# Stage one of an attention and experts kernel written out without its loop over pairs of batches

### What does this kernel compute?

```python
mod = (_silu(L0_c) @ L0_wmod).reshape(L0_c.shape[0], 6, 1, -1)
sa, ca, ga, sb, cb, gb = (mod[:, 0], ..., mod[:, 5])
ga = (2 * (ga >= 0) - 1) * jnp.maximum(jnp.abs(ga), 0.25)
gb = (2 * (gb >= 0) - 1) * jnp.maximum(jnp.abs(gb), 0.25)
h = _layernorm(x, axis=-1) * (1 + ca) + sa
x = x + ga * _L0_attn_ref(h, w_qkv, b_qkv, w_o, b_o)     # softmax(q k^T / 4) v, 16 heads
h = _layernorm(x, axis=-1) * (1 + cb) + sb
# experts: w = top-p (0.9) of softmax(h @ router_w.T)
#          out += (silu(h @ gate_w[e].T) * (h @ up_w[e].T)) @ down_w[e].T * w[:, e], 8 experts, I = 512
x = x + gb * _L0_ffn_ref(h, router_w, gate_w, up_w, down_w)
```

### What does the change do?

`run_stage_one` writes out all its iterations, n = -1 to 19, on all five engines. The loop and its register go; the call no longer passes the engine. Nothing in the bodies is edited.

```diff
@@ -298,14 +298,9 @@
 
             return (c, slot - 3) if slot >= 3 else (c.at(-1), slot + 5)
 
-        def run_stage_one(engine, iteration):
-
-            for n in range(-1, 6):
-                iteration(Batch(n // 2, n % 2))
-            with engine.Fori(3, (B - 2) // 2) as half:
-                iteration(Batch(half, 0))
-                iteration(Batch(half, 1))
-            for n in range(B - 2, B + 4):
+        def run_stage_one(iteration):
+
+            for n in range(-1, B + 4):
                 iteration(Batch(n // 2, n % 2))
 
         def run_first_late(step):
...
-            run_stage_one(sp, iteration)
+            run_stage_one(iteration)
...
-            run_stage_one(pool, iteration)
+            run_stage_one(iteration)
...
-            run_stage_one(act, iteration)
+            run_stage_one(iteration)
...
-            run_stage_one(dve, iteration)
+            run_stage_one(iteration)
...
-            run_stage_one(pe, iteration)
+            run_stage_one(iteration)
```

### What does the profiler show before the change?

One profiled execution on the slowest core, in us unless ns is written; L12 is line 12 of the kernel. 1 busy time (PEld: TensorE's weight loads), 2 busy tenths in 40 slices (PEclk: granted clock), 3 DMA queues, 4 the chain that ended last, 5 costly groups with the idle time before them and its releaser, 6 DMA issues. The chain is left out here.

```text
span 1356.8 us, 29404 instructions
## 1 busy us (share of the span) xinstructions
PE 1264.6 (93%) x9884; PEld 807.4 (60%) x9884; DVE 1006.3 (74%) x1862; ACT 685.1 (50%) x1312; POOL 631.8 (47%) x706
## 2 busy tenths in 40 slices
PE   5778999999999999888999899999999999999997
PEld 3336666666666666665656466656656556665665
DVE  4668777777777777555455777988787788879888
ACT  3466666666666666544334443543443444344442
POOL 3245555555555554455265234335323433535776
PEclk9679999999999999999999999999999999999999
DMA  6342222222222232001000100010010003000132
GB/s 193 95 108 67 67 68 64 63 66 66 66 65 60 58 107 60 21 9 48 0 1 1 47 1 1 1 48 2 1 35 16 1 2 109 1 1 24 44 90 94
DMA packets 81974, 63.49 MB, mean 47 GB/s; under 512 B 7328, under 2 KB 76864, under 8 KB 81728
## 3 DMA queue, kind: packets, MB, share of 16 engines
q1 hardware_dynamic: 81856, 61.95, 16.2%
HBM read 44.99 MB, written 16.81 MB: 46 GB/s over the span
## 5 line engine op out<-in xcount | busy, mean ns | idle before, releaser
L1561 PE MATMUL bank<-h2h,gu_h 128*128 (+2 forms) x640 | 188.9, 295 | 17.0 <-DVE hf_e L1211 15.3
L1232 DVE TENSOR_REDUCE mx<-bank 128x4 f32<-128x1024 f32 x128 | 155.8, 1218 | 45.4 <-PE bank L1611 44.5
L1561 PE MATMUL bank<-h2h,gu_l 128*128 (+2 forms) x640 | 188.0, 294 | 0.0
L1561 PE MATMUL bank<-h2l,gu_h 128*128 (+2 forms) x640 | 188.0, 294 | 0.0
L715 POOL TENSOR_TENSOR kst<-q,qst 128x512 f16<-128x512 f32 x80 | 92.8, 1160 | 199.3 <-ACT qst L1013 196.5
L795 ACT ACTIVATE prob<-bank 128x1024 f32<-128x1024 f32 x128 | 130.4, 1019 | 101.0 <-PE bank L1627 100.8
L1929 PE MATMUL bank<-dn_h,qst 128*128 128x256 f16 x640 | 175.8, 275 | 2.9 <-POOL kst L715 2.8
L1929 PE MATMUL bank<-dn_h,kst 128*128 128x256 f16 x640 | 175.6, 274 | 0.0
L1929 PE MATMUL bank<-dn_l,qst 128*128 128x256 f16 x640 | 175.6, 274 | 0.0
L563 POOL TENSOR_TENSOR hid_el<-hf_e,hid_eh 128x256 f16<-128x256 f32 x128 | 86.5, 676 | 150.5 <-ACT hid_eh L785 148.6
L715 POOL TENSOR_TENSOR kst<-hT,qst 128x512 f16<-128x512 f32 x80 | 93.7, 1172 | 119.3 <-ACT qst L1013 119.2
(11 more groups left out here) (233 smaller groups left out, 3286.2 us busy)
## 6 DMA issues: line engine op xcount, KB each, us to landing
qst<-q_scratch SPq DMA_DIRECT2D x96, 64.0 KB, 2.9
kst<-k_scratch SPq DMA_DIRECT2D x96, 64.0 KB, 3.1
xa<-in_x SPq DMA_DIRECT2D x16, 256.0 KB, 2.8
staged<-in_gate_t SPq DMA_DIRECT2D x8, 512.0 KB, 4.2
staged<-in_up_t SPq DMA_DIRECT2D x8, 512.0 KB, 5.0
staged<-in_down_t SPq DMA_DIRECT2D x8, 512.0 KB, 5.9
xr<-in_x SPq DMA_DIRECT2D x16, 256.0 KB, 2.7
residual<-xr SPq DMA_DIRECT2D x16, 256.0 KB, 2.2
```

The source lines that it names most:

```text
L1232: dve.tensor_reduce(mx[:, :, odd, col:col + 2].rearrange("p t i -> p i t"), bank[:, 0:2, :].rearrange("p i (t s) -> p i t s", t=TT), AX.X, ...
L1561: mm = pe.matmul(dst, w, a, start=(i == 0), stop=(i == len(terms) - 1))
```

### How long did it take before?

| | |
|---|---|
| time, median of 3 runs | 1351.98 us (1350.56 to 1352.66) |
| the profiled execution | 1358.58 us, span 1356.8 us, 29404 instructions |
| TensorE matmul (PE) | 1264.6 us, 93% of the span |
| VectorE (DVE) | 1006.3 us, 74% |
| ScalarE (ACT) | 685.1 us, 50% |
| GpSimd (POOL) | 631.8 us, 47% |
| instruction queues (q8, q14) | 70 and 48 packets, 1.15 and 0.39 MB |

### Faster or slower?

The edit hardly moved the run time (-0.4%).

The kernel takes 1346.91 us (median of 7 runs, 1345.99 to 1348.38) against 1351.98 us before (median of 7 runs of the same session). The ratio is 0.996, with a 95% interval of 0.9944 to 0.9976: 5.1 us less by the medians, 3.2 to 7.6 us less by the interval. The profiled execution took 1348.38 us with a span of 1346.6 us.

What follows compares the result with a forecast made beforehand. The prediction took TensorE to set the pace, busy 33.15 of 35.20 us a batch. From 1351.98 us it took 6.3 us saved and added 1 us for late code: about 1346.7 us, range 1344.0 to 1350.5.

Steps and rivals of the forecast that it cites:

- The size: Stage one's loop: eight batches fall from 281.0 to 275.2 us, some 0.5 us more from the lead-in batch; about 6.3 us.
- its allowance for gaps: Six more written-out bodies may bring one or two TensorE gaps that no engine explains; 1 us taken off the saving.
- The price of the longer program: Written-out code in stage one: one or two more TensorE gaps, taken for code that came late, 1 us.
- The rival: Each of six added bodies brings a 1.9 us gap, 11.4 us against 6.3; time 1357 us; slower given chance 0.05.
- The cause: Loop batches: sequencers work out register-held addresses ahead of matmuls and waits, 0.8 us a batch; written-out code needs none.
- the reading: The 0.8 us a loop batch is sequencers' work on register-held addresses, saved on the path as TensorE ends last.

### Why was the prediction right, and where its reading was wrong?

The time was forecast at 1346.7 us and came to 1346.9, from 1352.0; it was to be faster, and is.

**The size, right.** The forecast read the price of the loop from the one kernel that had both forms: 35.19 us for a batch in it and 34.40 for one written out, from one matmul of TensorE that comes once per batch, the marker, to the next. Written out, each of the former loop's batches takes 34.40 us but for one of 35.0. Eight batches went from 280.9 to 275.9 us, where the forecast was a saving of 5.8 us ahead of its allowance for gaps, and the batch that leads into them gave another 0.5 us (34.90 to 34.40 us). These 5.5 us agree with the 5.1 us of the medians (3.2 to 7.6 by the interval); the interval is too wide to judge the forecast's tenths. This sum holds whichever engine pays the 0.8 us, so it didn't need the cause that was given for it.

**The price of the longer program, nearly right.** One to two gaps of TensorE that no engine explains were feared, at 1 us in the sum. There is one, of 0.6 us. In four other kernels with TensorE's stage written out a gap of 0.6 to 1.1 us stands in the same batch, and none stands there in the three in which TensorE kept its loop. One of these three, that with GpSimd's subtraction cut short, has a gap of 0.9 us earlier, in a part that is written out in all the kernels. That it is code that came late fits this, but wasn't shown. The rival, six gaps of 1.9 us and a slower kernel, fell.

**The cause, wrong.** The 0.8 us a batch were put down to addresses held in registers, which the engines' sequencers work out ahead of the matmuls and waits of a batch. That register work does cost, but not by standing ahead of TensorE's matmuls: TensorE issues them at the same distance in both forms (0.11 us), and writing out TensorE alone gained nothing in the eight batches: 282.2 us for them, against 280.9. The main cause is a chain that begins at ScalarE and passes over GpSimd and VectorE. In the loop ScalarE has some 44 register instructions a batch, and between its activations they make the high half of q (a copy to 16 bits) late, 29.6 us behind the batch's marker against 29.0. GpSimd's subtraction of 1.16 us that follows runs at a later time and so stands in the way of VectorE for longer: the sum of the norm's statistics waits for its end and takes 0.83 to 0.86 us in place of 0.44. VectorE's product `hf_e` (gate times up) comes late behind that, and TensorE starts the next gate and up matmuls 0.5 us later (0.86 us in place of 0.36 behind the start of the last matmul). With the loop left on ScalarE alone a batch took 34.99 us against 34.41 written out whole, so ScalarE's loop is 0.58 of the 0.78 us. Written out on ScalarE alone, the kernel lost this wait in all eight batches, which took 276.9 us, 4.0 of the 5.0 us that the whole change brings there; its time was 1350.8 us (ratio 0.9977, interval 0.9965 to 0.999). Two tiny activations added to ScalarE in the kernel written out whole, where no engine has register work, made the high half of q 0.2 us later, the sum 0.19 us longer and the batch 0.19 us longer. With the loop and its registers on every engine, but GpSimd's subtraction done for an eighth of its columns, the sum took 0.16 us and the kernel 1346.9 us, as fast as the changed one. That kernel leaves out the sum's whole wait, where the change takes away about 0.4 of its 0.7 us, and also the waits of two later instructions of VectorE (0.53 and 0.55 us long before, 0.17 and 0.16 there). So it shows that the cost lies in this chain, and bounds it from above.

**The jumps back, no cost.** In the loop every second batch holds the jump on all engines. The distances of the markers alternate between 35.2 and 35.1 us, so a batch with the jump is longer by 0.1 us at most. The Trainium skill ("Runtime: NRT & Kernel Launch", Instruction fetch mechanics) says that a taken branch whose target is out of the current window of code forces a fetch ahead of the next instruction; no such stall on TensorE is seen at these jumps, and whether their target lay outside that window isn't known.

**VectorE and GpSimd.** In ten batches of each of seven traces (in the eight middle ones the sum takes 0.83 to 0.86 us in three of them, 0.63 in one, 0.44 to 0.45 in three) VectorE's sum ends 0.01 to 0.03 us behind GpSimd's subtraction, wherever it began. The Trainium skill ("SBUF — State Buffer", SBUF: two separate sides) calls the ports that these two share "an exclusive lock, not a bandwidth split", held for a whole instruction, and names a VectorE instruction with two SBUF inputs, beside a GpSimd instruction that reads SBUF, among those that need it. The sum has two inputs in SBUF, the subtraction reads SBUF, and the traces agree. VectorE's product with a constant, which has one input, took 0.16 us in one batch of the loop while GpSimd's next instructions ran.

**TensorE's own part, small.** In one place the reading holds. The distance of TensorE's matmuls across its wait for VectorE's `acc` (the experts' running sum), once per batch, is 1.03 us in the three kernels in which TensorE keeps its loop and 0.96 in the five in which it is written out, whatever the other engines have. With TensorE alone written out it fell too (1.03 to 0.96 us), but the batch didn't get shorter: TensorE came earlier to its waits for `hf_e`, and these grew from 9.0 to 10.3 us over the eight batches. So TensorE's share of 0.07 us a batch shows only once ScalarE's chain is out of the way.

What stays open: the other four engines' loops cost 0.2 us a batch together, and beyond TensorE's share this wasn't divided among them. Two whole times are off what their batches say: with TensorE alone written out the kernel took by its ratio of 0.9988 1.6 us less (interval 0.1 to 3.1) though its batches took 1.2 more, and with ScalarE alone left in the loop it took 0.3 us less (interval 1.4 more to 1.9 less) though they took 0.9 less. The second is within what the measurement leaves uncertain. The first is not; in its trace the part from the last marker on, which is the same in both kernels, took 801.2 us against 805.0 before, and why that part varies wasn't looked into.

### What carries over to other kernels?

If a kernel has the same body both in a loop and written out, the distance of one marker instruction in the two parts gives the size of an unrolling before anything is built. Here register work cost where it delayed a handoff, not where most of it was: the engine to write out was ScalarE, and TensorE, which is the busy one, gained nothing by itself. A tiny instruction with a long duration (0.86 us for 128x4 numbers, 0.16 alone) that ends with another engine's may be waiting for it, and moving either of them may be worth as much as the change: with GpSimd's subtraction cut short the kernel with its loop was as fast as the one without.

### What did the runs show of the hardware?

- VectorE's sum of 128x4 numbers took 0.44, 0.63 or 0.86 us, by how far GpSimd's 1.16 us subtraction had got when it began, and 0.16 us where that subtraction was cut to 0.30 us and had ended. The wait counts as busy time of VectorE, so no view of waits names it: VectorE was busy 212.6 us in the 281.0 us of the loop's batches and 208.1 us in the 275.9 us after, for the same 473 instructions.
- Extra work on ScalarE that made one activation 0.2 us later reached TensorE, over GpSimd and VectorE, as 0.19 us a batch.
- A loop of one turn left 28433 instructions against 28373 written out; its register values had become constants.
- TensorE's wait for `acc` is 0.07 us longer a batch with TensorE's own register work than without, in eight kernels of eight (6.1 us against 5.5 over the eight batches).
